# Two transformer layers on one core: one work list for all engines, with self attention placed inside cross attention and among experts

**Profiler page.** How to read it: one execution, slowest core, us unless ns; L and a number is a source line. 1 busy time by engine, 2 the same in 40 slices (tenths; PEclk the granted TensorE clock), 3 DMA queues, 4 the chain that set the end, 5 groups by cost and what they waited for, 6 DMA issues and landing times.

```text
span 852.9 us, 19545 instructions
## 1 busy us (share of the span) xinstructions
PE 767.1 (90%) x8007; PEld 475.4 (56%) x8007; DVE 589.0 (69%) x1400; ACT 420.0 (49%) x557; POOL 96.5 (11%) x95
## 2 busy tenths in 40 slices
PE   8889989989989779699977999899999999676997
PEld 3235755755756336497663566566556666443554
DVE  6888878778775775323688977786787664765354
ACT  4336666666667244254523556555655555132221
POOL 2611020020001130000511000200200001000000
PEclk9989999999999769799996999999999999778799
DMA  6733505305200505400006300261063000400000
GB/s 250 134 67 60 91 2 92 60 11 99 43 3 2 241 0 88 82 25 1 25 14 101 86 2 2 51 120 32 2 115 60 2 2 2 128 2 1 0 1 13
DMA packets 16507, 45.00 MB, mean 53 GB/s; under 512 B 6731, under 2 KB 6987, under 8 KB 15563
## 3 DMA queue, kind: packets, MB, share of 16 engines
q1 hardware_dynamic: 14403, 35.59, 21.0%
q0 software_dynamic: 1152, 4.19, 1.8%
q10 hardware_dynamic: 864, 3.96, 1.2%
HBM read 18.30 MB, written 0.26 MB: 22 GB/s over the span
## 4 chain that ended last, share of the span: by engine, by line
PE 77%; DVE 14%; ACT 3%; issue 3%; POOL 1%; SPq 0%; DMA 0%; DVEq 0%; POOLq 0%; ACTq 0%
PE pO L449 14%; PE pS L435 12%; PE pT L395 8%; PE pS L431 7%; PE pX L395 4%; PE pS L794 4%; DVE mx L1250 3%; PE pT L808 3%; PE pT L356 3%; PE pS L848 2%; PE pX L783 2%; PE pT L848 2%; DVE mm L1413 2%; PE pT L383 2%; DVE qst L1272 2%
## 5 line engine op out<-in xcount | busy, mean ns | idle before, releaser
L919 ACT ACTIVATE p_sb<-pS 128x1024 f32<-128x1024 f32 x144 | 145.2, 1023 | 130.1 <-PE pS L435 99.2
L435 PE MATMUL pS<-qst,big 128*128 128x256 bf16 x1024 | 194.0, 274 | 0.3 <-ACT mbf L919 0.3
L435 PEld LDWEIGHTS pS<-qst,big 128*128 128x128 bf16 x1024 | 96.2, 98 | 92.9 <-issue 23.4
L1252 DVE CUSTOM_DVE_ANT_0 pT<-pT,mbf 128x512 f32<-128x512 f32 x167 | 115.0, 704 | 39.4 <-PE pT L395 37.7
L395 PE MATMUL pT<-big,qst 96*128 96x512 bf16 x334 | 129.7, 389 | 10.3 <-DVE x_sb L1312 2.6
L1250 DVE TENSOR_REDUCE mx<-pT 128x1 f32<-128x512 f32 x167 | 110.1, 684 | 22.3 <-PE pT L395 21.3
L431 PE MATMUL pS<-identb,mbf 128*128 128x512 bf16 x256 | 98.7, 386 | 0.0
L919 ACT ACTIVATE ctx_sb<-pS 128x1024 f32<-128x1024 f32 x64 | 65.4, 1023 | 49.2 <-PE pS L435 49.1
L919 ACT ACTIVATE mbf<-pS 128x1024 f32<-128x1024 f32 x64 | 63.9, 1023 | 27.8 <-PE pS L435 27.4
L1252 DVE CUSTOM_DVE_ANT_0 pX<-pX,mbf 128x512 f32<-128x512 f32 x89 | 62.8, 705 | 18.6 <-PE pX L395 18.4
L395 PE MATMUL pX<-big,qst 96*128 96x512 bf16 x178 | 69.3, 390 | 4.3 <-DVE x_sb L1312 1.8
(11 more groups left out here) (246 smaller groups left out, 1110.6 us busy)
## 6 DMA issues: line engine op xcount, KB each, us to landing
big<-kp SPq DMA_DIRECT2D x384, 64.0 KB, 2.4
mraw<-in_mask POOLq DMA_DIRECT2D x8, 512.0 KB, 4.9
ctx_sb<-in_ctxt ACTq DMA_DIRECT2D x3, 1024.0 KB, 6.9
big<-in_w1t SPq DMA_DIRECT2D x1, 2304.0 KB
big<-in_w2t SPq DMA_DIRECT2D x1, 2304.0 KB
big<-in_wgu SPq DMA_DIRECT2D x1, 1760.0 KB
ctx_sb<-in_ctxt SPq DMA_DIRECT2D x4, 256.0 KB, 6.2
big<-in_wd SPq DMA_DIRECT2D x1, 880.0 KB
```

Of the source, the lines that this page charges most:

```text
L435: ins = mm_(o[:, i * 256:(i + 1) * 256], kst[(2 * n + half) % 4][:, p, k], qst[:, b, half * PU + p, :, :], start=(layer == 0), stop=True, ...
L919: nc.scalar.activation(p[:, i, :], tile[:, :], ACT.Exp).then_inc(free, 1)
L1252: v.tensor_tensor_reduce(tile[:, :], tile[:, :], mb[:, n % 2, kc * 512:(kc + 1) * 512], 1.0, -3e38, ALU.add, ALU.max, mx[:, h, kc:kc + 1]) ...
```

**Timings so far.**

| | before |
|---|---|
| time, median of 3 (lowest to highest) | 855.99 us (854.91 to 857.34) |
| profiled execution: its time, its span | 854.65 us, 852.9 us |
| TensorE matmuls busy (PE) | 767.1 us, 90% |
| VectorE busy (DVE) | 589.0 us, 69% |
| ScalarE busy (ACT) | 420.0 us, 49% |
| GpSimd busy (POOL) | 96.5 us, 11% |
| mean granted TensorE clock, as a share of full speed | 0.944 |

**Task.**

```python
x = x + L0_xattn(layernorm(x), ctx, ctx)          # softmax over 2048 keys, no mask
x = x + L0_attn(layernorm(x))                     # rotary embedding, windowed mask
x = x + L0_ffn(layernorm(x))                      # router: top 2 of 8 experts (128 -> 512 -> 128, gelu), and 1 shared
x = x + L1_xattn(layernorm(x), ctx, ctx, mask)    # mask over the 2048 keys
x = x + L1_attn(layernorm(x))                     # one key and value head, causal mask
x = x + L1_ffn(layernorm(x))                      # router: top 2 of 8 experts (128 -> 176 -> 128, silu gate), and 2 shared
return x
```

**Change tried.** The stage functions of every engine are replaced by one list, `PLAN`, of named items of work. Every engine walks through this list and issues its own part of each item, so the order of all engines is the order of the list. The order itself changes in these places:

- Units 4 to 7 of each cross attention also hold the whole self attention of batches 0 and 1, the preparation of batch 2, and the layer norm and router of the experts of batches 0 and 1 (layer 0) or of the same first group (layer 1).
- The rest of the self attention of batches 2 and 3 is mixed item by item with the experts of batches 0 and 1, in `middle` for layer 0 and in `ending` for layer 1.
- The self attention is prepared in groups of 2, 1 and 1 batches (`AG`), not of 3 and 1.
- The experts of layer 1 run in three groups of 2, 1 and 1 batches (`FG`), not in one group of four.
- The output of a self attention (`apv`) is summed in one of the three shared PSUM tiles, not in the output bank.
- The values of layer 1's first batch are projected in unit 7 of layer 0, its keys in `middle`. The expert weights of layer 0 are loaded once unit 5 is done. Several buffers are placed elsewhere.

```diff
+ORDER1 = [E1, E1 + 1] + list(range(E1))
...
-GROUPS = (range(LAST), range(LAST, B))
 HALVES = (range(B // 2), range(B // 2, B))
-NORMS = {("x", 0): range(B), ("a", 0): GROUPS[0], ("a", 1): GROUPS[1], ("f", 0): range(B), ("x", 1): HALVES[0], ("x", 2): HALVES[1],
-         ("a", 2): GROUPS[0], ("a", 3): GROUPS[1], ("f", 1): range(B)}
+AG = (range(2), range(2, 3), range(3, 4))
+FG = (HALVES, (range(2), range(2, 3), range(3, 4)))
+NORMS = {("x", 0): range(B), ("x", 1): HALVES[0], ("x", 2): HALVES[1]}
+NORMS.update({("a", 3 * layer + g): batches for layer in range(2) for g, batches in enumerate(AG)})
+NORMS.update({("f", layer, g): batches for layer in range(2) for g, batches in enumerate(FG[layer])})
+QUERIES = (range(B), *HALVES)
...
+CUTS = (14, 28, 48)
...
+def prep(layer, turn):
+    norm = ("a", turn)
+    return [("stats", norm), ("apply", norm), ("turn", norm), ("aq", turn), ("ak", turn), ("swapq", turn), ("av", turn), ("swapk", turn)]
+def background(layer):
+    out = {}
+    def put(u, kt, *items):
+        out.setdefault((u, kt), []).extend(items)
+    n0, t0 = layer * B, 3 * layer
+    for b in range(1, B):
+        n = n0 + b - 1
+        put(2 * b, 1, ("take", n))
...
+    items = prep(layer, t0)
+    for (u, kt), item in zip(((4, 11), (4, 13), (4, 15), (5, 0), (5, 1), (5, 3), (5, 4), (5, 5)), items):
+        put(u, kt, item)
+    for p in range(NP):
+        put(5, 6 + p, ("stq", t0, p))
+    put(5, 15, ("fill", "ka", layer))
+    for p in range(KPAIRS[layer]):
+        put(6, p, ("stk", t0, p))
+    if layer == 0:
+        put(6, 4, ("keep",))
+    for b, first in ((0, (6, 7)), (1, (6, 12))):
+        for i in range(HG):
+            u, kt = divmod(first[0] * KT + first[1] + i, KT)
+            put(u, kt, ("amax", layer, b, i))
+        put(u, kt, ("aneg", layer, b))
+    put(6, 12, ("ashift", layer, 0))
+    put(6, 14, ("attend", layer, 0, 0))
+    put(6, 15, ("attend", layer, 0, 1))
+    put(7, 1, ("apv", layer, 0), ("ashift", layer, 1))
+    put(7, 2, ("aturn", layer, 0))
+    put(7, 3, ("attend", layer, 1, 0))
+    put(7, 4, ("aback", layer, 0), ("attend", layer, 1, 1))
+    put(7, 5, ("aout", layer, 0))
+    put(7, 7, ("apv", layer, 1))
+    put(7, 8, ("aturn", layer, 1))
+    put(7, 9, ("aback", layer, 1))
+    put(7, 10, ("aout", layer, 1), ("stats", ("f", layer, 0)))
+    put(7, 12, ("apply", ("f", layer, 0)))
+    put(7, 13, ("turn", ("f", layer, 0)))
+    put(7, 14, ("route", layer, 0))
+    items = prep(layer, t0 + 1)
+    for (u, kt), item in zip(((6, 11), (6, 13), (6, 15), (7, 0), (7, 1), (7, 3), (7, 5), (7, 6)), items):
+        put(u, kt, item)
+    for p in range(NP):
+        put(7, 8 + p, ("stq", t0 + 1, p))
     return out
+def unit(layer, u, more):
+    n, half = layer * B + u // 2, u % 2
+    out = []
+    following = [(layer * B + v // 2, v % 2) for v in range(u + 1, 2 * B)]
+    for kt in range(KT):
+        todo = [("max", *following[ahead - 1], h, kc) for ahead, h, kc in MAXS.get(kt, ()) if ahead <= len(following)]
+        for bank in range(2):
+            out.append(("score", n, half, kt, bank))
+            out += todo[:1]
+            todo = todo[1:]
+        assert not todo
+        if kt % 2:
+            for back in (3, 2):
+                v, k = divmod(u * KT + kt - back, KT)
+                if v >= 0:
+                    out.append(("pv", layer * B + v // 2, v % 2, k))
+        if following:
+            if kt == MAX_STEPS - 1:
+                out.append(("xmax", *following[0]))
+            if kt == SHIFT_STEP:
+                out.append(("xshift", *following[0]))
+        out += more.get((u, kt), [])
+    return out
+def units(layer):
+    more, out = background(layer), []
+    n = layer * B
+    out += [("max", n, 1, h, kc) for _, h, kc in AHEAD]
+    for u in range(2 * B):
+        out += unit(layer, u, more)
+    out += [("pv", n + LAST, 1, kt) for kt in (KT - 2, KT - 1)] + [("take", n + LAST)]
+    return out
...
+def expert(g, i):
+    up = [("up0", g, i, k) for k in range(C0) if i < U0]
+    down = [("down0", g, i - 1, b) for b in FG[0][g]]
+    return up[:2] + down + up[2:]
+def self_chain(layer, b, *, maxima=True):
+    def a(*items):
+        return tuple((kind, layer, b, *rest) for kind, *rest in items)
+    out = [a(("amax", 0)), a(("amax", 1)), a(("amax", 2)), a(("amax", 3), ("aneg",)), a(("ashift",)), a(("attend", 0)), a(("attend", 1)),
+           a(("apv",)), a(("aturn",)), a(("aback",)), a(("aout",))]
+    return out
...
+def mix(a, b):
+    out, n, m = [], len(a), len(b)
+    i = j = 0
+    while i < n or j < m:
+        if j * n <= i * m and j < m or i == n:
+            out.append(b[j])
+            j += 1
+        else:
+            out.append(a[i])
+            i += 1
+    return out
...
+def middle():
+    p3 = prep(0, 2)
+    first = [(("xturn", 3),), (("xback", 3),), (("xout", 3), p3[0]), (p3[1], p3[2]), (p3[3],), (p3[4],), (p3[5],), (p3[6],), (p3[7],)]
+    stacks = singles([("stq", 2, p) for p in range(NP)] + [("stk", 2, p) for p in range(NP)])
+    second = self_chain(0, 3)
+    third = [(("stats", ("f", 0, 1)),), (("apply", ("f", 0, 1)), ("turn", ("f", 0, 1)))]
+    experts = singles([("up0", 0, 0, k) for k in range(C0)] + [item for i in range(1, U0 + 1) for item in expert(0, i)])
+    two = singles([("gt", 0), ("fill", "ka3", 0)] + [("stk", 1, p) for p in range(NP)]) + self_chain(0, 2)
+    keys = singles([item for kc in range(KC) for item in (("key", 4, kc), ("split", 4, kc))])
+    n1, n2, n3 = CUTS
+    out = mix(first, mix(two[:14], experts[:n1]))
+    out += mix(stacks, mix(keys + two[14:], experts[n1:n2]))
+    second[6] += (("mask", 0, 0), ("mload", 1))
+    out += mix(second, experts[n2:n3])
+    out += mix(third, experts[n3:])
+    out = flat(out)
+    out += [("fin", 0, 0), ("stats", ("x", 1)), ("up0", 1, 0, 0), ("apply", ("x", 1)), ("up0", 1, 0, 1), ("up0", 1, 0, 2), ("up0", 1, 0, 3),
+            ("turn", ("x", 1)), ("key", 5, 0), ("up0", 1, 1, 0), ("xq", 1), ("fill", "ones", 0), ("key", 5, 1), ("up0", 1, 1, 1), ("split", 5, 0),
+            ("xstack", 1, 0), ("xstack", 1, 1), ("mask", 0, 1), ("mload", 2), ("route", 0, 1), ("key", 5, 2),
+            ("split", 5, 1), ("xstack", 1, 2), ("xstack", 1, 3), ("key", 5, 3), ("gt", 1), ("down0", 1, 0, 2), ("down0", 1, 0, 3), ("up0", 1, 1, 2), ("up0", 1, 1, 3),
+            ("split", 5, 2), ("split", 5, 3)]
+    others = []
+    for i in range(2, U0 + 1):
+        others += expert(1, i)
+        if i < 6:
+            others.append(("xstack", 1, PU + i - 2))
+    others += [("exp table",), ("fill", "kst", 1)]
+    return out + weave(4, others)
...
+def experts1(g):
+    out = [("up1", g, 0, 0), ("up1", g, 0, 1)]
+    for i in range(1, U1 + 1):
+        up = [("up1", g, i, k) for k in range(C1) if i < U1]
+        down = [("down1", g, i - 1)] if i > 1 else []
+        out += down + up if i == 2 else up + down
+    return out
+def ending():
+    p3 = prep(1, 5)
+    first = [(("xturn", 7),), (("xback", 7),), (("xout", 7), p3[0]), (p3[1], p3[2]), (p3[3],), (p3[4],), (p3[5],), (p3[6],), (p3[7],)]
+    stacks = singles([("stq", 5, p) for p in range(NP)] + [("stk", 5, 0)])
+    second = self_chain(1, 3)
+    two = singles([("fill", "ka3", 1), ("stk", 4, 0)]) + self_chain(1, 2)
+    two += [(("stats", ("f", 1, 1)), ("apply", ("f", 1, 1)), ("turn", ("f", 1, 1))), (("route", 1, 1),)]
+    experts = singles(experts1(0) + [("fin", 1, 0)])
+    out = mix(first, mix(two[:6], experts[:10]))
+    out += mix(stacks, mix(two[6:], experts[10:18]))
+    out += mix(second, experts[18:])
+    out += mix([(("stats", ("f", 1, 2)), ("apply", ("f", 1, 2)), ("turn", ("f", 1, 2))), (("route", 1, 2),)], singles(experts1(1) + [("fin", 1, 1)]))
+    return flat(out) + experts1(2) + [("fin", 1, 2)]
+PLAN = opening0() + units(0) + middle() + units(1) + ending()
...
+            def apv(layer, b):
+                tile, ready, free = tiles.claim(("apv", layer, b))
                 pe.wait_ge(*free)
-                pe.wait_ge(o_taken, o_uses[key] + 1)
+                pe.wait_ge(va_ready, LOADED_V["av", 3 * layer + max(b - 1, 0)] + 1)
+                pe.wait_ge(filled, 3)
+                for half in range(2):
+                    ins = values(tile, ("a", layer, b, half), va_sb[:, b], 2 * half, half == 0, half == 1)
+                ins.then_inc(ready, 1)
...
+            def gate1(g, i, k):
+                cols = len(FG[1][g]) * T
+                tile, full, free = scores.full(("up1", g, i, k, 0))
+                act.wait_ge(*full)
+                m = (g * U1 + i) * C1 + k
+                if m >= 2:
+                    act.wait_ge(h_ready, m - 1)
+                nc.scalar.activation(silu[0:CW1, m % 2, 0:cols], tile[0:CW1, 0:cols], ACT.Silu).then_inc(free, 1)
...
+            for item in PLAN:
+                kind, *at = item
+                if kind == "score":
+                    score(*at)
+                elif kind == "max":
+                    max_chunk(*at)
+                elif kind == "pv":
```

(94 more changed lines are left out.)

1667 lines of the change are left out of this document (685 added, 982 removed).

**Predicted.** The prediction took TensorE to bound mid cross attention, and a dependent chain, with waits and then a lower clock, the two self attentions. Sum: 856 - 45 recovered + 9 added = 820 us, range 798 to 843.

**Effect.** The edit hardly moved the run time (+0.39%).

The kernel after takes 859.01 us, the median of 20 runs, against 856.02 us of the kernel before, the median of 20. The ratio is 1.0039, 95% interval [1.0023, 1.0054]: 0.4% slower, where 820 us were forecast. The ratio leaves out one execution of each kernel that was more than 1.5% above its fastest. The profiled execution has a span of 857.2 us (before: 852.9) and a mean granted clock of 0.962 (before: 0.944).

The account below looks back on a forecast made before the run.

Parts of the forecast that it names:

- Step 1: Around both self attentions: of 57 us lost to TensorE idle time and lower clock, four fifths, 45 us, come back.
- Step 2: Self attention of batches 0 and 1 moves into the last cross-attention units; the sum held no cost for it.
- Step 3: Layer-1 experts: same columns, smaller matmuls, about 1 us; exposed ScalarE and VectorE steps of the last one-batch group, 3 us.
- Step 4: ScalarE: exp alternating with gelu and silu adds some 14 table loads, 18 us; some 5 us reach TensorE.
- The way to the other side: Both mixed stretches: lists block at some 60 chain steps, 57 us stay lost, 9 us added, 865 us; slower 0.06.

**Why the forecast of a 4% gain was wrong.**

**The main cause: the single-batch expert groups of layer 1.** The kernel after took 859.0 us; with the last two single-batch groups joined into one group of two batches, and all else of the change kept, it took 837.3 us (before: 856.0). Those groups alone turn a gain of 2.1% into a loss of 0.4%, and they are more than half of the 39 us by which the forecast of 820 us missed. The traces place the 22 us: 15.3 in the stretch where the first expert group is mixed with the self attention of batches 2 and 3, and 6.3 behind it, where batches 2 and 3 take 44.8 us as two groups and 38.5 as one. What is behind them:

- A third layer norm and router pass, in the lists of the mixed stretch. With it the stretch takes 77.5 us, against 62.2 in the kernel with two groups and 61.8 in one with three groups and the pass moved behind the stretch. The work is the same (48.8 and 48.5 us at full clock); 10.6 us of the 15.3 are a lower granted clock, 0.80 on average against 0.94 and 0.99 in the two parts of the other, and 4.3 are idle time. This is not the pass alone: it begins 47 us into the stretch, and by then the stretch is 3.7 us behind with the clock down. Two more entries in the list had also put the softmax scores of batch 2 ahead of a pair of expert matmuls, where TensorE waited 1.6 us instead of 0.6. Moved behind the stretch the pass cost 11.2 us there, and the whole kernel took 855.3 us. With only the router's small VectorE operations left out for batches 2 and 3 it took 855.0, 4 us less than the kernel after.
- More and shorter runs of matmuls. In the kernel before, splitting the experts into 2, 1 and 1 batches, with one layer norm and router for all, cost 6.5 us (862.6 against 856.0); the last stretch went from 60.2 to 67.6 us.

**Step 1: four fifths of 57 us of idle time and clock loss around the two self attentions come back.** This was the large term, and it failed as a net figure: over the whole span 10 us of clock loss came back and 0.4 us of idle time. The step took every wait of the self attentions to be filled by whatever stands next to it on the list; it did not ask whether the mixed list has waits of its own. By stage it was half right. Layer 0: with its middle unmixed and all else of the change kept the kernel took 882.9 us, so mixing there is worth 24 us, most of it clock (of 22.5 us in the traces the clock is 18.7 and idle time 6.9, less 3.1 of work). Layer 1: with three groups, mixing was worth 1.5 us (860.5 unmixed, 859.0 mixed); with two groups, it let the kernel run in 837.3 us, where the unmixed end with one group took 847.0.

**Step 2: the self attention of batches 0 and 1 moves into the cross attention, at no cost.** This term was missing from the sum. TensorE is busy 95% of the cross attention of layer 0 (211.3 of 222.9 us), and the moved work, with other work that moved along, lengthened it by 24.9 us. What it left behind shrank little: without mixing, half of the self attention and the experts of batches 0 and 1 take 131.4 us where all of it took 137.5. So a chain of two batches is nearly as long as one of four. Only the filling with experts made the move worth 3.8 us by the first maximum of layer 1. In layer 1, whose keys have one head pair to stack and not eight, the move alone did pay: from the first score to the end it is 391.5 us in the profile of the kernel with an unmixed end and one group, and 396.8 before.

**Step 3: three groups have the same columns, so about 1 us, and 3 us for the last group.** Mis-sized: the measured price of three groups is 6.5 us in the kernel before, 13.5 us against one group at an unmixed end (860.5 against 847.0) and 22 us against two groups at a mixed one. The columns themselves were counted rightly: where expert matmuls follow one another, one of 512 columns starts 0.86 us before the next and one of 128 columns 0.21 us. What the sum left out is that each group brings its own layer norm and router and its own walk through all ten experts, with waits between short matmuls. At the unmixed end the traces part this: 5.2 us before the first expert matmul, where the extra pass stands, and 7.6 us from there on. TensorE's work, in busy time at full clock, grew by 15 us over the span.

**Step 4: some 5 us of 14 more table loads reach TensorE.** A little low in both count and share: there are 20 more loads, and with gelu and silu replaced by a function that needs no other table (23 of 24 loads gone, 29.5 us of ScalarE) the kernel took 849.1 us, 10 us less. That is a third of their time; the forecast had 5 of 18 us.

**The way to the other side that the prediction named,** lists that block at each chain step so that all 57 us stay lost, 865 us at a chance of 0.06 for slower, came near the measured 859 us. Its total was near for other reasons in part: mixing did give 24 us back in layer 0, and the longer cross attention and most of the price of the groups were not in its sum. That a mixed list can block is shown by two waits of the kernel after; the columns are what waited, for what, us in total, times, longest:

```profile
PE pT L815 <- DVE gates L1421: 5.9, 1, 5.9
...
PE pT L600 <- DVE xn L1175: 2.0, 2, 1.7
```

The first is one item, the transposed gates of the second group of layer 0, placed on TensorE's list a few items behind its router: all of TensorE's later work waited for it.

Not settled: how the 15.3 us of the mixed stretch divide between the pass and the order that it changes ahead of it, since no run has one without the other and the clock in that stretch differs between executions (0.80 in the kernel after; 0.91, and 72.1 us, in the fastest execution of the kernel with a shorter router and the same order); where in the smaller groups the 7 us besides the extra pass are lost; and how much of the 9 us more work in layer 0 comes from preparing self attention in three groups of batches instead of two, which was not run by itself.

**What to carry to other kernels.**

Filling the waits of a dependent chain with other work pays when the filler is whole and independent; when the filler is cut into smaller groups to make it available earlier, each group brings its own serial prologue and more waits between shorter matmuls, and that cost 22 us here against a gain of 19 without it. Before moving work out of a stage with waits, ask what the stage's length is set by: halving the batches in a latency-bound chain took 6 us off it and put 24 us on a stage that TensorE bounds. Count clock loss apart from idle time: of the 15 us that the mixed stretch of layer 1 lost, 11 were clock. And after an entry is added to a list that is mixed by length, look at what it moved ahead of itself, not only at its own cost.

**What the runs showed of the hardware.**

The router pass of layer 0's second group, for which TensorE waited 5.9 us, took 6.4 us from the reduction behind its exponential to its gates (393.37 to 399.76 us), where that of the first group took 3.4 (300.25 to 303.68). VectorE and GpSimd together in the kernel after (start us, length us, engine, line, operation):

```profile
300.66 0.17 DVE L1388 TENSOR_TENSOR kf<-kf,r1c 128x16 f32<-128x16 f32 x1
...
396.58 1.18 POOL L1567 TENSOR_TENSOR p_sb<-p_sb,kp 128x512 f32<-128x512 f32 x1
396.78 0.17 DVE L1392 TENSOR_REDUCE r1c<-kf 128x2 f32<-128x16 f32 x1
396.98 0.81 DVE L1388 TENSOR_TENSOR kf<-kf,r1c 128x16 f32<-128x16 f32 x1
```

The same 128x16 operation with two SBUF inputs takes 0.17 us alone and 0.81 us beside a GpSimd operation: it ends at 397.79 us, just after GpSimd's at 397.76. A reduction with one input beside the same GpSimd operation keeps its 0.17 us. The Trainium skill, page "SBUF — State Buffer", section "SBUF: two separate sides", says that a VectorE operation with two SBUF inputs and a GpSimd operation that reads SBUF take an exclusive lock on a shared port pair, and that the loser waits for the whole instruction. This trace agrees.

A change of ScalarE's table takes 1283 ns in all 24 cases. It starts at most 0.16 us after the instruction before it, and in 16 of the 24 the next one follows within 0.02 us; one of these:

```profile
301.98 0.59 ACT L1013 COPY o_sb<-pO 128x512 f32<-128x512 f32 x1 [0.27 <-PE pO L709]
...
302.58 1.28 ACT L1090 ACT_TABLE_LOAD   x1
...
303.88 0.47 ACT L1090 ACTIVATE v_sb<-pS,sm_sb 128x256 f32<-128x256 f32 x1
```

The load starts 0.01 us after the copy ends and the activation follows 0.02 us after the load. The Trainium skill, page "ScalarE: Activation LUTs", section "What ACT_TABLE_LOAD costs", gives about 1283 ns for the load, which agrees, and about 1380 ns of drain beside it, which this trace does not show.
